# Eight consecutive tokens per partition in the load of x, and the attention's weights loaded in the same stage

## The chip, the core and the metric

The kernel runs on one core of a Trainium2 chip. The metric is the device time of one execution in microseconds (us). The engines' names in the profile are PE (TensorE, matrix products and transposes), ACT (ScalarE), DVE (VectorE), POOL (GpSimd) and SP (SyncE, which here issues all DMA transfers).

## What is computed

The input x has 4 images of 96 x 96 tokens with 128 channels, in float32. Four layers follow one another, each added to x after a group norm of it; only the first concerns the change:

```
x = x + _L0_conv_ref(_gn(x), W_qkv, b_qkv, W_proj, b_proj)      # window attention
x = x + _L1_conv_ref(_gn(x), w, b, gamma, beta)                 # grouped convolution, batch norm
x = x + _L2_conv_ref(_gn(x), ...)                               # convolution stack
x = x + _L3_conv_ref(_gn(x), ...)                               # convolution stack

def _gn(v, G=32, eps=1e-05):
    g = v.reshape(B_, H_, W_, G, C_ // G)
    m = jnp.mean(g, axis=(1, 2, 4), keepdims=True)
    s = jnp.var(g, axis=(1, 2, 4), keepdims=True)
    return ((g - m) / jnp.sqrt(s + eps)).reshape(v.shape)
```

In DRAM x lies token after token, 128 channels (512 B) each. The kernel wants it with the channels across the 128 partitions.

## The kernel before

The program is a row of stages. Each stage is a block in which every engine has its own hand-written list of instructions, ordered among engines by semaphores; all engines meet at a barrier at a block's end. The first three stages are `load_stage`, `group_norm_stage` and `attention_stage`. x stays in SBUF all the time as `sh.x` (`x_res` in the profile): 128 partitions of 36,864 tokens.

`load_stage` (L158 to L211) brings x in and turns it. It works by spans of 1024 tokens (512 KB), 36 in all, and by chunks of half a span, 512 tokens, one PSUM bank. A loop of 12 rounds of three spans runs on each engine:

- SP (L175) waits until the ring's buffer `raw[:, i]` has been turned (semaphore `turned`) and issues the transfer of a span into it. The ring has three buffers. Partition p receives tokens p, 128 + p, 256 + p and so on of the span: eight pieces of 512 B. Before the loop it issues the constants (L171), which hold the identity matrix for the transposes.
- PE (L189) waits for the span to land and for a free bank (`kept`), and makes four transposes of 128 x 128 for each chunk. Six of the eight banks are used.
- ACT (L201) copies the bank to `sh.x`, 512 elements in a row. The compiler puts an activation-table load at the head of the loop's body, so one runs in each round.
- DVE (L210) computes `bn_stats` of the chunk for the group norm.

`group_norm_stage` (L229) aggregates the statistics and makes scale and shift for each image with a short chain of small DVE operations.

`attention_stage` (L310) begins with the transfers of its weights (L361 to L363: `at_w` 384 KB, `at_bias` 3 KB, `at_tables` 160 KB), all on the semaphore `w_in`. ACT, DVE and PE each wait for it (48, all three) before anything else. POOL meanwhile sets the buffers `v_bd` (L388, three) and `k_bd` (L390, two) to zero; ACT waits for the first three (`zeroed`), SP for all five before its first transfer of k (L372). PE's first product (L590) makes the bias of the output, DVE adds to it (`at_b_out`, L521), ACT normalises the first 256 tokens (`at_xn`, L441), and then PE's `project_in` (L605) starts the pipeline of 144 steps.

Of the kernel before, what the change touches and what calls it, by code (L numbers as in the profile page):

```python
# [19 lines left out]
ACT = mybir.ActivationFunctionType  # L20
AX = mybir.AxisListType

P = 128
SIDE = 96
IMG = SIDE * SIDE
BANK = 512
# [16 lines left out]
C_ID, C_GAVG = 0, 128  # L43
# [111 lines left out]
CHUNKS = 2 * LOAD_RING  # L155


def load_stage(sh, x_dram, const_dram):  # L158
    nc = sh.nc
    rounds = sh.tokens // (LOAD_RING * LOAD_T * P)  # L160
    with ExitStack() as ctx:
        raw = sh.sb(ctx, "load_raw", [P, LOAD_RING, LOAD_T, P])
        const_in = sh.sem("load_const_in")
        raw_in = [sh.sem(f"load_raw_in{i}") for i in range(LOAD_RING)]
        turned, kept, counted = sh.sem("load_turned"), sh.sem("load_kept"), sh.sem("load_counted")
        x_v = x_dram.rearrange("(g i t p) c -> p i t g c", i=LOAD_RING, t=LOAD_T, p=P)
        block = ctx.enter_context(nc.Block())

        @block.sync
        def _(sp):  # L170
            sp.dma_start(sh.const[:, :], const_dram).then_inc(const_in, 16)  # L171
            with sp.Fori(0, rounds) as g:
                for i in range(LOAD_RING):
                    sp.wait_ge(turned, g * CHUNKS + 2 * i + 2)
                    sp.dma_start(raw[:, i], x_v[:, i, :, bass.ds(g, 1), :].rearrange("p t g c -> p (t g) c"))\  # L175
                        .then_inc(raw_in[i], 16)

        @block.tensor
        def _(pe):
            pe.sem_inc(turned, CHUNKS)  # L180
            pe.wait_ge(const_in, 16)
            with pe.Fori(0, rounds) as g:
                for n in range(CHUNKS):
                    i, half = n // 2, n % 2
                    if half == 0:
                        pe.wait_ge(raw_in[i], g * 16 + 16)
                    pe.wait_ge(kept, g * CHUNKS + n + 1)
                    for t in range(4):
                        last = nc.tensor.transpose(  # L189
                            sh.bank[n][:, t * P:(t + 1) * P], raw[:, i, 4 * half + t, :],  # L190
                            sh.const[:, C_ID:C_ID + P])
                    last.then_inc(turned, 1)

        @block.scalar
        def _(act):
            act.sem_inc(kept, CHUNKS)
            with act.Fori(0, rounds) as g:
                for n in range(CHUNKS):
                    chunk = g * CHUNKS + n
                    act.wait_ge(turned, chunk + 1 + CHUNKS)  # L200
                    nc.scalar.activation(sh.x[:, bass.ds(chunk * BANK, BANK)], sh.bank[n][:, :],  # L201
                                         ACT.Copy).then_inc(kept, 1)

        @block.vector
        def _(dve):
            with dve.Fori(0, rounds) as g:
                for n in range(CHUNKS):
                    chunk = g * CHUNKS + n
                    dve.wait_ge(kept, chunk + 1 + CHUNKS)
                    nc.vector.bn_stats(sh.stats[:, bass.ds(chunk * 6, 6)],  # L210
                                       sh.x[:, bass.ds(chunk * BANK, BANK)]).then_inc(counted, 1)  # L211

# [97 lines left out]
def attention_stage(sh, w_dram, b_dram, tables_dram):  # L310
    nc, B = sh.nc, sh.images
    with ExitStack() as ctx:

        w = sh.sb(ctx, "at_w", [P, 6 * P])
        tables = sh.sb(ctx, "at_tables", [P, T_END])
        bias = sh.sb(ctx, "at_bias", [P, 6])
# [20 lines left out]
            "w_in", "bv_done", "b_out", "zeroed", "xn", "v", "k",  # L337
# [21 lines left out]
        @block.sync  # L359
        def _(sp):  # L360
            sp.dma_start(w[:, :], w_dram).then_inc(s["w_in"], 16)  # L361
            sp.dma_start(bias[:, :], b_dram).then_inc(s["w_in"], 16)
            sp.dma_start(tables[:, :], tables_dram).then_inc(s["w_in"], 16)  # L363
            sp.wait_ge(s["zeroed"], 5)

            def spread(q, i):

                sp.wait_ge(s["k_r"], q + 1)
                if not is_prologue(q):
                    sp.wait_ge(s["scores"], q - 1)  # L370
# [12 lines left out]
            sp.wait_ge(kbd_in[1], 64 * (last_step // 2))  # L383
# [48 lines left out]
        def _(act):  # L432
            act.wait_ge(s["w_in"], 48)
# [84 lines left out]
        def _(dve):  # L518
            dve.wait_ge(s["w_in"], 48)
# [67 lines left out]
        def _(pe):  # L587
            pe.wait_ge(s["w_in"], 48)

# [847 lines left out]
def program(nc, x, const, at_w, at_b, at_tables, c1_w, c1_b, bn, w2, w3, out):  # L1437
    images = x.shape[0] // IMG
    with ExitStack() as ctx:
# [3 lines left out]
        with ExitStack() as resident:  # L1443
            sh.x = sh.sb(resident, "x_res", [P, sh.tokens])
            load_stage(sh, x, const)
            group_norm_stage(sh, "gn0", IMG // BANK)
            attention_stage(sh, at_w, at_b, at_tables)
# [87 lines left out]
```

## Time and profile before

| | us |
|---|---|
| median of 3 runs | 2451.2 (2449.58 to 2453.36) |
| the profiled execution | 2451.15 |
| its span, first to last instruction | 2449.3 |
| end of the load stage (DVE's last statistics) | 85.67 |
| start of the attention's `project_in` on PE | 97.91 |

The profile is of one execution. A line of the timeline gives start, length, engine, program line, operation, output <- inputs, how many, and in brackets the idle time before it and what ended it. SPq is SP's queue of issues, PEld PE's loading of weights. "Landing" is the time from the issue of a transfer to its arrival. The whole program's shares of busy time (PE 83%, DVE 69%) say little of the load stage, where the limits are others; it is read from its own stretch.

### The profile page before, as it was taken

What the parts mean: (1) busy time and instruction counts of PE and PEld (TensorE: products, weight loads), DVE (VectorE), ACT (ScalarE), POOL (GpSimd) and SP (SyncE); (2) the same over time, 40 slices, a digit from 0 to 9 for tenths busy, and PEclk for the clock granted to TensorE, in tenths of its full rate; (3) what the DMA queues carried; (4) which work ended last, traced back from release to release, by engine and by line L of the source; (5) the groups of instructions that cost most, each with busy time, mean ns of one, the idle gap of its engine ahead of it and who ended that gap; (6) DMA issues with size and microseconds to landing.
All of it is one profiled execution on the core that took longest, in us unless ns stands there. A gap on an engine that the chain in (4) does not pass through costs nothing. (4 is left out here: it accounts for less than half of the span.)

```text
span 2449.3 us, 74821 instructions
## 1 busy us (share of the span) xinstructions
PE 2036.9 (83%) x30446; PEld 1076.8 (44%) x30446; DVE 1683.8 (69%) x3438; ACT 1168.9 (48%) x2597; POOL 1079.8 (44%) x1227
## 2 busy tenths in 40 slices
PE   6699889988998899859992049999996499999996
PEld 5455555555555555535551013444442133333332
DVE  4589999999899989942225955666664455566553
ACT  6576667666676667622223414444432044333330
POOL 0377777776777777759304723222210131111100
PEclk8899999999999999969996569999999599999997
DMA  8300000000000000002225931444434224444444
GB/s 230 102 24 24 21 21 22 24 21 19 24 22 21 21 24 21 21 10 90 99 98 221 393 131 50 134 133 142 140 110 140 92 62 107 127 126 127 118 99 109
DMA packets 240572, 215.47 MB, mean 88 GB/s; under 512 B 123248, under 2 KB 228464, under 8 KB 238192
## 3 DMA queue, kind: packets, MB, share of 16 engines
q1 hardware_dynamic: 240240, 210.77, 28.3%
q8 instruction: 241, 3.95, 0.7%
q14 instruction: 91, 0.75, 0.1%
HBM read 78.29 MB, written 75.50 MB: 63 GB/s over the span
## 5 line engine op out<-in xcount | busy, mean ns | idle before, releaser
L1181 POOL TENSOR_SCALAR l_x<-l_x,l_scale,l_shift 128x384 f32<-128x384 f32 x192 | 155.4, 810 | 600.5 <-PE banks L1408 600.5
L423 POOL TENSOR_TENSOR at_prob<-at_prob,at_inv 128x512 f32<-128x512 f32 x288 | 294.2, 1042 | 116.6 <-DVE at_inv L563 111.4
L489 ACT ACTIVATE at_prob<-at_prob 128x512 f32<-128x512 f32 x288 | 181.9, 632 | 306.2 <-DVE at_prob L553 306.2
L1371 PE MATMUL banks<-l_a,l_taps 128*32 128x384 f32 x3456 | 310.9, 490 | 8.4 <-ACT l_r L1231 8.4
L1386 PE MATMUL banks<-l_above,l_taps 128*32 128x384 f32 x1728 | 310.2, 492 | 2.8 <-ACT l_above L1245 1.8
L1386 PE MATMUL banks<-l_below,l_taps 128*32 128x384 f32 x1728 | 308.9, 492 | 0.0
L605 PE MATMUL banks<-at_xn,at_w 128*64 128x256 f32 x2336 | 286.0, 387 | 1.8 <-ACT at_xn L441 1.4
L1241 ACT ACTIVATE l_above<-l_below 96x384 f32<-96x384 f32 x144 | 75.5, 524 | 414.8 <-DVE l_below L1314 414.8
L1314 DVE SCALAR_TENSOR_TENSOR l_below<-banks,l_b,l_old 128x384 f32<-128x384 f32 x144 | 89.0, 618 | 217.7 <-PE banks L1386 187.7
L1300 DVE COPY l_old<-l_a 32x384 f32<-32x384 f32 x576 | 208.4, 362 | 26.1 <-ACT l_a L1218 14.9
L644 PE MATMUL banks<-const,at_prob 128*128 128x128 f32 x1152 | 184.0, 287 | 50.1 <-POOL at_prob L423 47.1
L404 POOL TENSOR_TENSOR at_turn<-at_turn,at_tables 128x256 f32<-128x256 f32 x292 | 215.3, 758 | 1.0 <-ACT at_turn L460 0.9
L802 PE MATMUL banks<-x_res,c_w 32*32 32x380 f32 (+2 forms) x6912 | 194.7, 491 | 14.9 <-issue 8.2
L1408 PE MATMUL banks<-l_x,l_m_b 128*32 128x384 f32 x1536 | 169.7, 510 | 33.4 <-DMA l_x<-x_mid 19.9
L1371 PEld LDWEIGHTS banks<-l_a,l_taps 128*32 128x32 f32 x3456 | 120.0, 110 | 175.8 <-issue 175.8
L605 PEld LDWEIGHTS banks<-at_xn,at_w 128*64 128x64 f32 x2336 | 155.4, 137 | 90.6 <-issue 25.1
L561 DVE TENSOR_REDUCE at_total<-at_prob 128x8 f32<-128x512 f32 x288 | 188.1, 653 | 0.0
L1419 PE MATMUL banks<-l_rows,l_m 128*32 128x384 f32 x1536 | 168.3, 506 | 21.1 <-DMA l_rows<-l_r 11.4
L1218 ACT ACTIVATE l_a<-banks,l_bias 128x384 f32<-128x384 f32 x192 | 112.0, 583 | 153.8 <-PE banks L1408 104.9
L1386 PEld LDWEIGHTS banks<-l_above,l_taps 128*32 128x32 f32 x1728 | 110.3, 110 | 166.0 <-issue 161.2
L550 DVE TENSOR_REDUCE at_top<-banks 128x8 f32<-128x512 f32 x240 | 163.9, 683 | 25.2 <-PE banks L633 24.8
L553 DVE TENSOR_TENSOR at_prob<-banks,at_top 128x512 f32<-128x512 f32 x240 | 166.0, 692 | 8.2
(142 smaller groups left out, 3616.4 us busy)
## 6 DMA issues: line engine op xcount, KB each, us to landing
l_x<-x_mid SPq DMA_DIRECT2D x48, 768.0 KB, 4.4
l_rows<-l_r SPq DMA_DIRECT2D x768, 48.0 KB, 2.0
at_k_bd<-at_k SPq DMA_DIRECT2D x584, 32.0 KB, 1.8
load_raw<-in_x SPq DMA_DIRECT2D x36, 512.0 KB, 4.8
y<-c_y SPq DMA_DIRECT2D x96, 192.0 KB
bn_y<-y SPq DMA_DIRECT2D x8, 2304.0 KB, 11.0
x_mid<-x_res SPq DMA_DIRECT2D x8, 2304.0 KB, 15.6
x_mid<-l_x SPq DMA_DIRECT2D x24, 768.0 KB, 3.7
```

Of the source, the lines that this page charges most:

```text
L404: last = nc.gpsimd.tensor_tensor(grid, grid, tables[:, at:at + WIN].unsqueeze(1).broadcast_to([P, 4, WIN]), ALU.mult)
L423: nc.gpsimd.tensor_tensor(prob[i][p][:, :, :], prob[i][p][:, :, :], inv[i][p][:, :].unsqueeze(2).broadcast_to([P, HEADS, WIN]), ALU.mult). ...
L489: nc.scalar.activation(prob[j % 2][p][:, :, :], prob[j % 2][p][:, :, :], ACT.Exp).then_inc(s["exped"], 1)
L561: nc.vector.reduce_sum(total[p][:, :], prob[i][p][:, :, :], AX.X).then_inc(s["summed"], 1)
L605: last = nc.tensor.matmul(out[part, :], w[:, m * P + P // 2 * half:m * P + P // 2 * (half + 1)], xn[i][:, :], start=True, stop=True)
L644: last = nc.tensor.transpose(ps_t[p][:, hp * P:(hp + 1) * P], prob[i][p][:, 2 * hp:2 * hp + 2, :].rearrange("p h m -> p (h m)"), sh.const[ ...
L802: last = nc.tensor.matmul(out[:, r0:r1, c0:c1], w[quarter(r), dy + 1, dx + 1, :], image[quarter(r), top + r0 + dy:top + r1 + dy, c0 + dx:c ...
L1300: last = nc.vector.tensor_copy(grid(old[q][block_rows(i), k % OLD_RING[q], :]), a[block_rows(q), k % A_RING, 1 + i:1 + i + 3 * TR + 1:TR, ...
L1371: last = nc.tensor.matmul(grid(acc(k)[block_rows(c), :]), e[:, dy + 1, dx, :], a[:, k % A_RING, rows_, dx:dx + SIDE], start=(dy, dx) == TA ...
L1386: last = nc.tensor.matmul(grid(acc(k)[block_rows(c), :]), d[:, i, dx, block_rows(c)], of[i][:, groups(k), dx:dx + SIDE], start=False, stop ...
L1408: last = nc.tensor.matmul(ps_a[block_rows(c), :], m1_b[:, t // TILES, block_rows(c)], x_tile(t), start=True, stop=True)
L1419: last = nc.tensor.matmul(grid(ps_f[block_rows(c), :]), m3[:, block_rows(c)], rows[:, k % ROWS_RING, i:i + TR, :], start=True, stop=True)
```

## The change

Three things are done.

1. In the load, partition p of a span receives the tokens 8p to 8p + 7, which lie one behind the other in DRAM: one piece of 4 KB. The four transposes of a chunk then give tokens that are eight apart, so ACT's copy sorts them: it reads the bank by token (step 128 elements) and writes runs of four tokens with a step of eight into `sh.x`. A chunk fills half of every group of eight tokens, so DVE waits for both chunks of a span before it takes statistics of either half. The layout of `sh.x` is the same as before.
2. The loops are written out, and all eight banks are used.
3. `at_w`, `at_bias` and `at_tables` are allocated beside `sh.x` and are issued by SP in the load stage, behind the last span. SP waits for them at the stage's end, and the attention's three waits for `w_in` are gone.

The diff, cut to its core:

```
-        x_v = x_dram.rearrange("(g i t p) c -> p i t g c", i=LOAD_RING, t=LOAD_T, p=P)
+        x_v = x_dram.rearrange("(g p t) c -> p g (t c)", t=LOAD_T, p=P)
...
         @block.sync
-            sp.dma_start(sh.const[:, :], const_dram).then_inc(const_in, 16)
-            with sp.Fori(0, rounds) as g:
-                for i in range(LOAD_RING):
-                    sp.wait_ge(turned, g * CHUNKS + 2 * i + 2)
-                    sp.dma_start(raw[:, i], x_v[:, i, :, bass.ds(g, 1), :].rearrange("p t g c -> p (t g) c"))\
-                        .then_inc(raw_in[i], 16)
+            for n, (tile, dram) in enumerate(first_drams):
+                if n == 1:
+                    for g in range(spans):
+                        i = g % LOAD_RING
+                        if g >= LOAD_RING:
+                            sp.wait_ge(turned, 2 * (g - LOAD_RING + 1))
+                        sp.dma_start(raw[:, i].rearrange("p t c -> p (t c)"), x_v[:, g, :]).then_inc(raw_in[i], 16)
+                sp.dma_start(tile[:, :], dram).then_inc(late_in if n else const_in, 16)
+            sp.wait_ge(late_in, 16 * (len(first_drams) - 1))
...
         @block.tensor
+            for n in range(2 * spans):
+                g, half = n // 2, n % 2
+                if half == 0:
+                    pe.wait_ge(raw_in[g % LOAD_RING], 16 * (g // LOAD_RING + 1))
+                wait(pe, kept, n - 7)
+                for t in range(4):
+                    last = nc.tensor.transpose(sh.bank[n % 8][:, t * P:(t + 1) * P],
+                                               raw[:, g % LOAD_RING, 4 * half + t, :], sh.const[:, C_ID:C_ID + P])
...
         @block.scalar
-                    nc.scalar.activation(sh.x[:, bass.ds(chunk * BANK, BANK)], sh.bank[n][:, :],
-                                         ACT.Copy).then_inc(kept, 1)
+                out = sh.x[:, g * LOAD_SPAN:(g + 1) * LOAD_SPAN].rearrange("p (n t) -> p n t", t=LOAD_T)
+                nc.scalar.activation(out[:, :, 4 * half:4 * half + 4],
+                                     sh.bank[n % 8].rearrange("p (t n) -> p n t", t=4), ACT.Copy).then_inc(kept, 1)
...
         @block.vector
-                    dve.wait_ge(kept, chunk + 1 + CHUNKS)
+                dve.wait_ge(kept, n // 2 * 2 + 2)
...
 def attention_stage
-            sp.dma_start(w[:, :], w_dram).then_inc(s["w_in"], 16)
-            sp.dma_start(bias[:, :], b_dram).then_inc(s["w_in"], 16)
-            sp.dma_start(tables[:, :], tables_dram).then_inc(s["w_in"], 16)
...
-            act.wait_ge(s["w_in"], 48)
...
-            dve.wait_ge(s["w_in"], 48)
...
-            pe.wait_ge(s["w_in"], 48)
```

SP in the load stage and at the start of the attention, before (ISA and REGISTER_ALU are the loop's arithmetic; the rows from L172 to the branch run twelve times):

```order
L171 DMA const<-in_const 128x608
L172 UNCONDITIONAL_BRANCH
L172 ISA
L175 ISA [waits load_turned]
L175 DMA load_raw<-in_x 128x8x128
L174 REGISTER_ALU
```

SP behind that loop, before, at the end of the load (L161) and at the start of the attention:

```order
L161 UNCONDITIONAL_BRANCH
L359 UNCONDITIONAL_BRANCH [waits barrier_Pool_Activation_PE_DVE_SP_release]
L361 DMA at_w<-in_at_w 128x768
L362 DMA at_bias<-in_at_b 128x6
L363 DMA at_tables<-in_at_tables 128x320
```

SP in the changed kernel, the whole load stage:

```order
L178 DMA const<-in_const 128x608
L177 DMA load_raw<-in_x 128x1024 x3
L177 DMA load_raw<-in_x 128x1024 [waits load_turned] x33
L178 DMA at_w<-in_at_w 128x768
L178 DMA at_bias<-in_at_b 128x6
L178 DMA at_tables<-in_at_tables 128x320
L161 UNCONDITIONAL_BRANCH [waits load_late_in]
L350 UNCONDITIONAL_BRANCH [waits barrier_Pool_Activation_PE_DVE_SP_release]
```

The three transfers of weights moved from behind the barrier of the attention to behind the last span, and the wait for them is at the end of the load stage.

ACT at the head of the load's loop, before:

```order
L201 ISA [waits load_turned]
L201 ACT_TABLE_LOAD
L201 ACTIVATE x_res<-banks 128x512
L200 REGISTER_ALU
L201 ISA [waits load_turned]
L201 ACTIVATE x_res<-banks 128x512
```

ACT in the changed kernel, up to the attention's first operation:

```order
L200 ACT_TABLE_LOAD
L200 ACTIVATE x_res<-banks 128x128x4 [waits load_turned] x72
L161 UNCONDITIONAL_BRANCH
L240 UNCONDITIONAL_BRANCH [waits barrier_Pool_Activation_PE_DVE_SP_release]
L243 ACT_TABLE_LOAD
L243 ACTIVATE gn_t<-gn_t 128x4 [waits gn0_asked]
L224 UNCONDITIONAL_BRANCH
L419 UNCONDITIONAL_BRANCH [waits barrier_Pool_Activation_PE_DVE_SP_release]
L428 ACTIVATE at_xn<-x_res,gshift,gscale 128x256 [waits at_zeroed]
```

The table load left the loop and stands once, and the copy has a pattern of three dimensions; the attention's first operation waits for POOL's memsets alone, where it waited for `at_w_in` too.

## Rows read from the trace of the kernel before

**Rows 1.** The page's 40 slices of the span: DMA busy share in tenths, and rate.

```profile
DMA  8300000000000000002225931444434224444444
GB/s 230 102 24 24 21 21 22 24 21 19 24 22 21 21 24 21 21 10 90 99 98 221 393 131 50 134 133 142 140 110 140 92 62 107 127 126 127 118 99 109
```

**Rows 2.** Waits, first 86 us: waiter <- releaser: us in total, times, longest.

```profile
DVE stats L210 <- ACT x_res L201: 39.2, 22, 10.5
PE banks L189 <- DMA load_raw<-in_x: 28.2, 22, 7.2
...
PE banks L189 <- ACT x_res L201: 2.4, 2, 1.6
...
SPq L175 <- PE banks L189: 50.6, 32, 3.5
```

**Rows 3.** Timeline of the load stage: its start, the table loads, its end.

```profile
0.75 0.40 SPq L171 DMA_DIRECT2D const<-in_const  x1
1.53 77.27 SPq L175 DMA_DIRECT2D load_raw<-in_x  x36
...
7.17 5.38 PE L189 MATMUL banks<-const,load_raw 128*128 128x128 f32 x24 [7.17 <-DMA load_raw<-in_x]
8.39 1.28 ACT L201 ACT_TABLE_LOAD   x1 [8.39 <-PE banks L189]
...
79.53 1.28 ACT L201 ACT_TABLE_LOAD   x1 [0.54 <-PE banks L189]
...
82.75 1.09 PE L189 MATMUL banks<-const,load_raw 128*128 128x128 f32 x8 [0.95 <-DMA load_raw<-in_x]
...
84.38 1.29 DVE L210 BATCH_NORM_STATS2 stats<-x_res  x2 [0.31 <-ACT x_res L201]
```

**Rows 4.** The instructions of L175: times to landing.

```profile
DMA to landing us min/median/max: 3.9/4.8/7.5
```

**Rows 5.** DMA of 10 to 80 us, and single issues elsewhere: KB each, us to landing.

```profile
DMA packets 33368, 16.82 MB, mean 240 GB/s; under 512 B 512, under 2 KB 33368, under 8 KB 33368
...
q1 hardware_dynamic: 33368, 16.82, 86.0%
...
at_w<-in_at_w SPq DMA_DIRECT2D x1, 384.0 KB, 2.9
...
l_x<-x_mid SPq DMA_DIRECT2D x1, 768.0 KB, 4.1
```

**Rows 6.** Windows: each engine's busy time, then PE clock, DMA share, GB/s.

```profile
3.00:8.00 5.00, 0.83 (x4) 0.84 (x5) 0.00 (x0) 0.00 (x0) 0.00 (x0) 1.00 1.01 280
...
1340.00:1380.00 40.00, 0.00 (x0) 0.00 (x0) 39.59 (x62) 20.50 (x22) 31.63 (x16) 0.50 1.01 418
```

**Rows 7.** Eight transposes in the timeline, and the clock in windows like those above.

```profile
22.09 1.09 PE L189 MATMUL banks<-const,load_raw 128*128 128x128 f32 x8 [1.34 <-DMA load_raw<-in_x]
...
50.32 1.96 PE L189 MATMUL banks<-const,load_raw 128*128 128x128 f32 x8 [1.65 <-DMA load_raw<-in_x]
...
22.00:24.00 2.00, 1.09 (x8) 0.86 (x8) 1.34 (x3) 1.96 (x4) 0.00 (x0) 1.00 1.00 295
...
52.00:54.00 2.00, 1.28 (x7) 1.01 (x6) 1.39 (x2) 0.76 (x2) 0.00 (x0) 0.50 0.92 242
```

**Rows 8.** Six evictions and six statistics in a row, and groups by form.

```profile
35.70 3.09 ACT L201 ACTIVATE x_res<-banks 128x512 f32 x6
36.47 3.66 DVE L210 BATCH_NORM_STATS2 stats<-x_res  x6 [2.95 <-ACT x_res L201]
...
L472 ACT ACTIVATE at_o<-banks 128x128 f32<-128x128 f32 x240 | 55.7, 302 | 0.0
...
L201 ACT ACTIVATE x_res<-banks 128x512 f32 x72 | 38.8, 599 | 10.8 <-PE banks L189 10.3
...
L201 ACT ACT_TABLE_LOAD x12 | 15.4, 1283 | 19.6 <-PE banks L189 19.6
...
L475 ACT ACTIVATE at_o<-banks 128x32 f32<-128x32 f32 x48 | 10.9, 235 | 0.0
```

**Rows 9.** Timeline at the start of the attention.

```profile
93.14 0.35 SPq L361 DMA_DIRECT2D at_w<-in_at_w  x1
93.15 1.45 POOL L388 MEMSET at_v_bd<- 128x512 f32 x3 [92.70 <-POOLq L231]
...
94.53 1.84 POOL L390 MEMSET at_k_bd<- 128x1024 f32 x2
97.00 0.50 PEld L590 LDWEIGHTS banks<-at_bias,at_w 128*128 128x128 f32 x2 [6.13 <-DMA at_tables<-in_at_tables]
...
97.16 0.60 ACT L441 ACTIVATE at_xn<-x_res,gshift,gscale 128x256 f32<-128x256 f32 x1 [5.71 <-DMA at_tables<-in_at_tables]
...
97.91 3.68 PE L605 MATMUL banks<-at_xn,at_w 128*64 128x256 f32 x16 [0.33 <-DVE at_b_out L521]
...
100.89 0.72 POOL L397 TENSOR_TENSOR at_k<-at_turn 128x256 f32<-128x256 f32 x1 [4.52 <-DVE at_turn L531]
```

More of the change, by code:

```diff
@@ L178, in _ @@
+            sp.wait_ge(late_in, 16 * (len(first_drams) - 1))
         @block.tensor
         def _(pe):
-            pe.sem_inc(turned, CHUNKS)
             pe.wait_ge(const_in, 16)
[L182 to L192, printed above, removed]
+            for n in range(2 * spans):
[6 more added lines that the diff above has]
+                                               raw[:, g % LOAD_RING, 4 * half + t, :], sh.const[:, C_ID:C_ID + P])
+                last.then_inc(turned, 1)
@@ L194, in _ @@
         @block.scalar
         def _(act):
[L196 to L200, printed above, removed]
-                    nc.scalar.activation(sh.x[:, bass.ds(chunk * BANK, BANK)], sh.bank[n][:, :],
-                                         ACT.Copy).then_inc(kept, 1)
+            for n in range(2 * spans):
+                g, half = n // 2, n % 2
+                act.wait_ge(turned, n + 1)
+                out = sh.x[:, g * LOAD_SPAN:(g + 1) * LOAD_SPAN].rearrange("p (n t) -> p n t", t=LOAD_T)
+                nc.scalar.activation(out[:, :, 4 * half:4 * half + 4],
+                                     sh.bank[n % 8].rearrange("p (t n) -> p n t", t=4), ACT.Copy).then_inc(kept, 1)
@@ L204, in _ @@
         @block.vector
         def _(dve):
-            with dve.Fori(0, rounds) as g:
-                for n in range(CHUNKS):
-                    chunk = g * CHUNKS + n
-                    dve.wait_ge(kept, chunk + 1 + CHUNKS)
-                    nc.vector.bn_stats(sh.stats[:, bass.ds(chunk * 6, 6)],
-                                       sh.x[:, bass.ds(chunk * BANK, BANK)]).then_inc(counted, 1)
+            for n in range(2 * spans):
+                dve.wait_ge(kept, n // 2 * 2 + 2)
+                nc.vector.bn_stats(sh.stats[:, n * 6:(n + 1) * 6], sh.x[:, n * BANK:(n + 1) * BANK]).then_inc(counted, 1)
@@ L307, in tile_before, with attention_stage @@
         return self.b * TILES + (self.r - 1) * 4 + 1 + i
-def attention_stage(sh, w_dram, b_dram, tables_dram):
+def attention_stage(sh, weights):
     nc, B = sh.nc, sh.images
     with ExitStack() as ctx:
-        w = sh.sb(ctx, "at_w", [P, 6 * P])
-        tables = sh.sb(ctx, "at_tables", [P, T_END])
-        bias = sh.sb(ctx, "at_bias", [P, 6])
+        w, bias, tables = weights
         b_out = sh.sb(ctx, "at_b_out", [P, 1])
@@ L336, in attention_stage @@
         s = {n: sh.sem(f"at_{n}") for n in (
-            "w_in", "bv_done", "b_out", "zeroed", "xn", "v", "k",
+            "bv_done", "b_out", "zeroed", "xn", "v", "k",
             "qk", "k_turned", "q_kept", "q_turned",
@@ L1444, in program @@
             sh.x = sh.sb(resident, "x_res", [P, sh.tokens])
-            load_stage(sh, x, const)
+            at_weights = (sh.sb(resident, "at_w", [P, 6 * P]), sh.sb(resident, "at_bias", [P, 6]),
+                          sh.sb(resident, "at_tables", [P, T_END]))
+            load_stage(sh, x, ((sh.const, const), *zip(at_weights, (at_w, at_b, at_tables))))
             group_norm_stage(sh, "gn0", IMG // BANK)
-            attention_stage(sh, at_w, at_b, at_tables)
+            attention_stage(sh, at_weights)
             sh.recycle()
```

8 lines of the change are left out of this document (4 added, 4 removed).

## Prediction

> **What bounds the kernel now.** I read the page's slices first, then the waits of the first 86 us, then the timeline of that stretch. The slices show that DMA is the fullest resource in the first slice and a half and near nothing in the attention behind it [rows 1]; the change touches only this beginning. The waits say who is late in it: PE stands 28.2 us for `load_raw` to land and only 2.4 us for ACT to free a bank, and SP stands 50.6 us for PE to free a buffer [rows 2]. So the stage is a ring: SP issues a span of 512 KB, it lands, PE turns it in eight transposes, the buffer is free, SP issues again; three spans are under way. The ACT table load, which stands at the head of each loop round, is a good clock for it: the first is at 8.39 us and the twelfth at 79.53 us, so a round of three spans takes 71.14/11 = 6.47 us, or 2.16 us a span [rows 3]. PE's first transpose is at 7.17 us, and the last span's first one at 82.75 us: 75.6 us for 35 spans, again 2.16 us each [rows 3]. The stage ends with DVE's last statistics at 84.38 + 1.29 = 85.67 us [rows 3].
>
> What is a cycle of 6.47 us made of? The median time from issue to landing is 4.8 us, the shortest 3.9 us [rows 4]; the other 1.67 us is PE's eight transposes (1.09 us warm, 1.96 us cold [rows 7]) and the hand-over back to SP. The DMA engines are busy at a share of 0.86 [rows 5]: near their limit, but not on it, so the latency of a transfer counts as well as its rate. The other engines have room. ACT takes 3.09 us for six evictions and DVE 3.66 us for six statistics [rows 8]; with the first one's length taken off, that is 0.49 us and 0.60 us from one to the next, or 35 us and 43 us for all 72.
>
> **Long rows in the transfer: the main term.** Before, a span is 1024 pieces of 512 B: nearly every packet of the stage is under 2 KB [rows 5]. Now a partition takes eight consecutive tokens, 4 KB in one piece, and the span is 128 pieces. With 512 B pieces and full engines (share 1.01) the rate is 280 GB/s, so a span costs 1.87 us of all sixteen; where 18 KB rows are moved the share is also 1.01 and the rate is 418 GB/s, so a span would cost 1.25 us [rows 6]. 4 KB lies between. For the latency of a lone transfer with long rows I have 384 KB in 2.9 us (3 KB rows) and 768 KB in 4.1 us (6 KB rows) [rows 5]; 512 KB is a third of the way, 3.3 us, against the 3.9 us of the shortest now: 0.6 us less. What a transfer waits behind the others is 4.8 - 3.9 = 0.9 us now, and I let it shrink with the engines' time, 0.9 x 1.25/1.87 = 0.6 us: 0.3 us less. So landing goes from 4.8 to 3.9 us, and the cycle from 6.47 to 5.57 us.
>
> **The loop written out** takes away register arithmetic and branches between a landing and PE's first transpose, and eleven of the twelve table loads of 1.28 us on ACT [rows 8]. The trace bounds the first: from nothing, since PE waits for data there, to some tenths a round; I take 0.07 us, which makes the cycle 5.5 us. The table loads I cost at nothing: 11 x 1.28 = 14 us of ACT, but PE's wait for ACT is 2.4 us in the whole stage [rows 2], and ACT itself idles 19.6 us before the table loads and 10.8 us before evictions [rows 8]. Eight banks in place of six work on the same 2.4 us, so also nothing. If that cover is gone, in a cycle of 4.7 us, the removal is what keeps ACT at 3 x 2 x 0.49 = 2.9 us and out of the way; DVE then needs 3.6 us.
>
> Sum over the steady part: 35 spans x (6.47 - 5.5)/3 = **11.3 us less**. The ends of the cycle are 4.7 us (lone landing 3.3, warm PE 1.09, hand-over 0.3) and 6.1 us (landing 0.4 us better and nothing else), that is 20.7 and 4.3 us less.
>
> The Trainium skill, page "DMA: Bandwidth & Descriptors", section Specifications, puts the smallest transfer for line rate at 512 B. By that rule the longer rows gain nothing, and this term would be about 2 us and not 11.3. The trace disagrees in the two windows of the sentence above on 280 and 418 GB/s, though those differ in direction too (the second also stores), so I keep the rule as a rival.
>
> **The start.** Constants (304 KB) are issued at 0.75 us and the first span at 1.53 us, yet PE starts at 7.17 us [rows 3]. Together they are 816 KB, a little more than the 768 KB that lands in 4.1 us, so with long rows I expect about 0.75 + 4.5 = 5.3 us: **1.9 us less**; ends 0.6 (the lone gain) and 2.2 us.
>
> **The end.** DVE now waits for both halves of a span before the first of its two statistics, since each half fills four of every eight tokens. On the last span this puts one more statistics behind the last eviction: **0.6 us more** [rows 8]. In the middle it costs nothing, since DVE waits for ACT 39.2 us [rows 2]. The 547 KB of weights are issued right behind the last span, without a wait, and SP then stands until they have landed. The last span needs about 3.5 us from its landing to DVE's end (82.75 to 85.67, and 0.6); the weights need 547 KB at 280 to 418 GB/s, 1.3 to 2.0 us, behind it. They are hidden by about 1.5 us; nothing else is queued behind SP's wait but the barrier.
>
> **ACT's pattern.** The eviction now reads a bank with a step of 128 elements and writes runs of four with a step of eight. The trace has no such operation. Nearest is the attention's `at_o`, which reads pairs 64 elements apart and writes pairs: 302 ns for 128 elements and 235 ns for 32, or 0.7 ns an element, where the plain eviction has 599 ns for 512, less than 0.8 ns for each beyond those 128 [rows 8]. So I take 0.6 us as before, from one to the next 0.49 us; upper bound in the rivals.
>
> The Trainium skill, page "SBUF — State Buffer", section Specifications, gives SBUF lines of 16 B and PSUM lines of 8 B, and says a crossing to a new line without a second hit costs. The writes here fill a 16 B line each, but every read of a bank goes to a new PSUM line; the `at_o` rows, which cross lines every second element in PSUM and in SBUF, show no such price.
>
> **Weights during the load.** Before, at_w, at_bias and at_tables are issued at 93.14 us, behind a barrier; PE's first matmul waits for them until 97.00 us, ACT's first `at_xn` until 97.16 us, and project_in starts at 97.91 us [rows 9]. Without that wait the next to be late is POOL: ACT also waits for the three memsets of v_bd, done at 93.15 + 1.45 = 94.60 us [rows 9]. `at_xn` then starts at about 94.7, ends at 95.3, and PE follows at 95.4 us (the bias product and `at_b_out`, some 1 us, are done by then): **2.5 us less**. SP's wait for five memsets (96.37 us) is in front of the first k transfer, issued only after POOL's first rotation at 100.89 us (98.4 us then), so it hides. Ends: 1.5 us (PE is cold here either way, and its phase may cost 1 us) and 3.2 us.
>
> **Sum.** 11.3 + 1.9 - 0.6 + 2.5 = 15.1 us. The profiled execution took 2451.15 us, with a span of 2449.3; its time is the median of the runs (2451.2) to a tenth. 2451.15 - 15.1 = 2436.0 us.
>
> **Rivals.** *Row length doesn't matter* (0.14): the engines stay at 1.87 us a span, only the waits get shorter; for it speaks that the engines are at a share of 0.86 already and that the faster window moves other data. The cycle stays at 6.3 us: 35 x 0.17/3 = 2 us, no gain at the start, then -0.6 and +2.5: 3.9 us, 2447 us. The 512 B rule of the Trainium skill named above gives this case. *All terms at their good end* (0.22): the transfers don't queue, and PE, less idle, is granted the full clock more often. Now it changes between 1.00 and 0.50 within the stage, and eight transposes cost 1.09 or 1.96 us [rows 7]. Cycle 4.7 us: 20.7 + 1.9 - 0.6 + 2.5 = 24.5 us, 2426.7 us. *Cold PE* is the other way round: at the low clock a span is about 1.75 us of PE, three 5.25 us, so PE all cold would nearly become the bound, with a cycle near 6: 35 x 0.47/3 + 3.8 = 9 us, 2442 us; for it, gaps remain after each span (0.06). *The weights' gain fails* (0.05), if something other than them holds ACT or PE: 2438.5 us. *Slower: ACT becomes the bound through the strided read* (0.04). The stage after would run 7 us plus 72 times ACT's pitch; it is as long as now, with 2.5 us from the weights set off, at (88.2 - 7)/72 = 1.13 us, more than twice today's 0.49. At three times, 1.47 us, it is 7 + 106 = 113 us, 25 us more than those 88.2: 2476 us. Against it stand the `at_o` rows. The line rule of the Trainium skill named above is this one.
>
> **How the numbers follow.** The forecast, cycle 5.2 to 5.8 us, has 0.49, with 2432 to 2440 us as its own range. To hold 8 in 10 the range takes in the good end and most of the poor one: 2424 to 2446 us. This kernel's measurement tells about 0.2%, 4.9 us, from no change. Faster by more: forecast, good end, cold PE, failed weights and part of the first rival, 0.89; within: the rest of it, 0.07; slower: 0.04.
>
> **What would show it.** Right: spans 1.8 us apart, landing near 3.9 us, first transpose near 5.3 us, DVE's end near 73 us; ACTIVATE of the load still 0.6 us; one table load; no wait at attention's first matmul, and 2.5 us less from group norm's end to project_in. Wrong: a landing near 4.6 us (row length doesn't count), ACT above 0.6 us, SP last at the stage's barrier behind the weights, or a change behind 110 us that none of these terms explains.

## The result

| | before | changed |
|---|---|---|
| median of 13 runs each, us | 2451.03 (2447.91 to 2454.73) | 2443.79 (2440.63 to 2448.55) |
| ratio, 95% interval | | 0.9971 (0.9962 to 0.9979) |
| the profiled execution, us | 2451.15 | 2445.47 |
| its span | 2449.3 | 2443.7 |

The change brings 7.2 us by the medians. The forecast was 15.1 us, so the direction was right and the size twice too large; 2443.8 lies in the range, but on its poor side. A second set of 11 runs of the changed kernel (below, after_again) gave 2439.41 against 2450.13, a ratio of 0.9964 (0.9953 to 0.9974).

The profile after, the rows that answer to [rows 1]; the first is the granted clock:

```profile
PEclk8899999999999999969996569999998599999997
DMA  7200000000000000002226932444434224444434
GB/s 256 80 24 23 22 21 22 23 21 21 24 21 22 21 23 23 21 10 99 97 96 234 394 112 53 135 140 135 140 109 137 95 61 111 127 128 120 119 95 111
```

Waits of the first 80 us (waiter, releaser, us in total, times, longest), as in [rows 2], with SP's:

```profile
DVE stats L207 <- ACT x_res L200: 33.1, 27, 8.1
...
PE banks L190 <- DMA load_raw<-in_x: 27.4, 24, 5.5
...
SPq L177 <- PE banks L190: 56.7, 33, 4.9
SPq L161 <- DMA at_tables<-in_at_tables: 3.6, 1, 3.6
SPq L161 <- PEq L161: 3.5, 1, 3.5
```

PE still waits 27.4 us for spans to land, hardly less than the 28.2 us of [rows 2]. ACT no longer holds PE at all. SP waits for the last weights, but then as long again for the barrier: the weights are hidden.

Timeline of the load stage's start and end (answers to [rows 3]), with the time to landing of L177 ([rows 4]):

```profile
0.73 1.28 ACT L200 ACT_TABLE_LOAD   x1 [0.73 <-PEq L1515]
...
5.50 4.74 PE L190 MATMUL banks<-const,load_raw 128*128 128x128 f32 x24 [5.50 <-DMA load_raw<-in_x]
...
71.72 5.38 PE L190 MATMUL banks<-const,load_raw 128*128 128x128 f32 x24 [1.44 <-DMA load_raw<-in_x]
...
77.76 1.29 DVE L207 BATCH_NORM_STATS2 stats<-x_res 128x6 f32<-128x512 f32 x2 [0.42 <-ACT x_res L200]
...
DMA to landing us min/median/max: 3.4/4.5/6.0
```

The load ends at 77.76 + 1.29 = 79.05 us, where it ended at 85.67: 6.6 us of the forecast 12.6. In windows (columns as in [rows 6]) of the steady part, the changed kernel and, below it, the kernel before:

```profile
8.00:70.00 62.00, 41.41 (x253) 34.58 (x252) 40.68 (x64) 34.95 (x64) 0.00 (x0) 0.86 0.81 263
...
10.00:82.00 72.00, 49.10 (x268) 40.39 (x267) 42.30 (x67) 50.60 (x80) 0.00 (x0) 0.79 0.86 240
```

A span is 0.524 MB, so at 263 GB/s one comes every 1.99 us, where one came every 2.16 to 2.18 us. All the windows below are read this way. A cycle of the ring of three is 3 x 1.99 = 5.97 us: less than 6.47, but not 5.5. And the engines got idler (0.81 after 0.86), not fuller.

Timeline at the start of the attention (answers to [rows 9]), up to the first exponential (L476):

```profile
86.53 1.45 POOL L376 MEMSET at_v_bd<- 128x512 f32 x3 [86.09 <-POOLq L224]
...
86.57 0.56 PE L574 MATMUL banks<-at_bias,at_w 128*128 128x1 f32 x2 [2.24 <-PEq L224]
...
88.17 0.60 ACT L428 ACTIVATE at_xn<-x_res,gshift,gscale 128x256 f32<-128x256 f32 x1 [3.35 <-POOL at_v_bd L376]
...
88.92 3.68 PE L589 MATMUL banks<-at_xn,at_w 128*64 128x256 f32 x16 [1.79 <-ACT at_xn L428]
...
94.01 3.68 PE L589 MATMUL banks<-at_xn,at_w 128*64 128x256 f32 x16 [1.41 <-ACT at_xn L428]
...
101.21 0.63 ACT L476 ACTIVATE at_prob<-at_prob 128x512 f32<-128x512 f32 x1
```

project_in starts 9.87 us after the load's end, before it was 97.91 - 85.67 = 12.24 us: 2.4 us, as forecast, and POOL is the one that is late now, as forecast. But the second group of sixteen products also takes 3.68 us, where it took 1.95 us before:

```profile
103.02 1.95 PE L605 MATMUL banks<-at_xn,at_w 128*64 128x256 f32 x16 [1.43 <-ACT at_xn L441]
...
108.44 0.63 ACT L489 ACTIVATE at_prob<-at_prob 128x512 f32<-128x512 f32 x1
```

The first exponential comes 101.21 - 79.05 = 22.16 us after the load's end and came 108.44 - 85.67 = 22.77 us after it. Of the 2.4 us, 0.6 us are left in this execution. At that point the changed kernel is 7.2 us ahead; in the profiled executions it ends 5.6 us ahead, in the medians 7.2. I take what lies between for chance: see the last section.

### The profile page after: what moved, and what is told of

It is laid out like the page before. It is cut to its first block and busy times, and to the rows that moved or that the text cites. A ratio compares the mean times of both kernels' runs of the same rounds, so it can differ in the third digit from the quotient of the medians.

```text
span 2443.7 us, 74199 instructions
## 1 busy us (share of the span) xinstructions
PE 2036.0 (83%) x30446; PEld 1077.4 (44%) x30446; DVE 1682.8 (69%) x3438; ACT 1155.0 (47%) x2586; POOL 1079.1 (44%) x1227
## 5 line engine op out<-in xcount | busy, mean ns | idle before, releaser
L476 ACT ACTIVATE at_prob<-at_prob 128x512 f32<-128x512 f32 x288 | 181.9, 632 | 307.0 <-DVE at_prob L539 306.9
L786 PE MATMUL banks<-x_res,c_w 32*32 32x380 f32 (+3 forms) x6912 | 195.6, 492 | 16.8 <-issue 9.9
```

What stands on the lines that cost most here:

```text
L476: nc.scalar.activation(prob[j % 2][p][:, :, :], prob[j % 2][p][:, :, :], ACT.Exp).then_inc(s["exped"], 1)
L786: last = nc.tensor.matmul(out[:, r0:r1, c0:c1], w[quarter(r), dy + 1, dx + 1, :], image[quarter(r), top + r0 + dy:top + r1 + dy, c0 + dx:c ...
```

## Experiments

All but rows4k_loop start from the changed kernel. "Load's end" is the end of DVE's last statistics of the stage, "to exp" the time from there to the attention's first exponential, both from the timeline; us a span is from the rate in a window of the steady part. The ratio is to the runs of the kernel before on the same chip; it needn't be the quotient of the two medians beside it.

| kernel | us a span | load's end | to exp | median | before, same chip | ratio (95%) |
|---|---|---|---|---|---|---|
| before | 2.18 | 85.67 | 22.77 | 2451.03 | | |
| changed | 1.99 | 79.05 | 22.16 | 2443.79 | 2451.03 | 0.9971 (0.9962, 0.9979) |
| after_again | 2.01 | 79.64 | 20.80 | 2439.41 | 2450.13 | 0.9964 (0.9953, 0.9974) |
| rows512 | 2.15 | 83.61 | 20.95 | 2446.41 | 2449.05 | 0.9994 (0.9980, 1.0008) |
| rows4k_loop | 2.05 | 80.01 | 24.43 | 2446.62 | 2452.09 | 0.9977 (0.9966, 0.9988) |
| weights_back | 2.08 | 80.48 | 23.11 | 2443.80 | 2449.05 | 0.9981 (0.9969, 0.9994) |
| warm | 1.95 | 77.20 | 19.53 | 2445.46 | 2449.05 | 0.9988 (0.9976, 1.0000) |
| pe_warm3 | 1.99 | 77.44 | 20.47 | 2438.66 | 2450.13 | 0.9956 (0.9942, 0.9970) |
| split2 | 1.94 | 77.06 | 21.95 | 2441.51 | 2450.13 | 0.9977 (0.9962, 0.9992) |
| ring4 | 1.62 | 65.61 | 21.03 | 2434.55 | 2452.09 | 0.9925 (0.9908, 0.9943) |
| ring6_rows512 | 1.81 | 72.95 | 22.11 | 2438.89 | 2452.09 | 0.9948 (0.9929, 0.9966) |
| ring6 | 1.28 | 54.72 | 22.14 | 2417.72 | 2449.05 | 0.9875 (0.9850, 0.9899) |
| ring6_warm | 1.32 | 55.51 | 21.28 | 2423.69 | 2452.09 | 0.9874 (0.9855, 0.9893) |

The load stage of the changed kernel, with nothing changed in it, ended at 79.05, 79.64 and (in warm) 77.20 us, at 1.95 to 2.01 us a span, so a stage time is good to about 1.5 us and a total is not good for less than about 3 us. Among these three the order follows the granted clock in the window of 8 to 70 us: 0.86, 0.83 and 0.94, at 263, 261 and 269 GB/s. The row of warm:

```profile
8.00:70.00 62.00, 38.38 (x256) 31.57 (x254) 41.44 (x65) 35.38 (x65) 0.00 (x0) 0.94 0.82 269
```

### rows512: the long rows undone

```
-        x_v = x_dram.rearrange("(g p t) c -> p g (t c)", t=LOAD_T, p=P)
+        x_v = x_dram.rearrange("(g t p) c -> p g t c", t=LOAD_T, p=P)
...
+                nc.scalar.activation(sh.x[:, n * BANK:(n + 1) * BANK], sh.bank[n % 8], ACT.Copy).then_inc(kept, 1)
```

> The changed kernel with one part undone: a partition again receives eight pieces of 512 B, tokens 128 apart, and ACT copies a bank in a row; written-out loops, eight banks and early weights stay. Theory (the row length made the steady gain): spans are 2.10 to 2.16 us apart instead of 1.99, landing back to a median of 4.8 us, the load ends at 83 to 85.5 us instead of 79.05, the whole is 4.5 to 6 us slower than the changed kernel, that is 1 to 3 us faster than before. Rival (the written-out loops and the missing table loads made it): spans stay at 2.0 us, the load ends near 79 to 80 us, the time stays at 2444.

Measured: 244 GB/s, 2.15 us a span, landing back to a median of 4.8 us, load's end 83.61 us. The theory holds: with three buffers the long rows are worth 4 to 6 us of the stage. The total, 2446.41 us, is 2.6 us below before by the medians, but its ratio, 0.9994, can't be told from no change; its interval begins, at 0.9980, where that of the changed kernel ends. PE starts at 5.75 us and not at 7.17, though this kernel has the rows of before. In the steady part the written-out loop shows nothing: 2.15 us a span, where before has 2.16 to 2.18.

```profile
5.75 5.39 PE L190 MATMUL banks<-const,load_raw 128*128 128x128 f32 x24 [5.75 <-DMA load_raw<-in_x]
...
8.00:78.00 70.00, 45.33 (x263) 37.46 (x261) 42.35 (x67) 37.60 (x67) 0.00 (x0) 0.85 0.87 244
```

### rows4k_loop: the long rows alone, in the old loop

```
-        x_v = x_dram.rearrange("(g i t p) c -> p i t g c", i=LOAD_RING, t=LOAD_T, p=P)
+        x_v = x_dram.rearrange("(g i p t) c -> p i g (t c)", i=LOAD_RING, t=LOAD_T, p=P)
...
+                    nc.scalar.activation(out[:, :, 4 * half:4 * half + 4],
+                                         sh.bank[n].rearrange("p (t n) -> p n t", t=4), ACT.Copy).then_inc(kept, 1)
...
-                    dve.wait_ge(kept, chunk + 1 + CHUNKS)
+                    dve.wait_ge(kept, g * CHUNKS + n // 2 * 2 + 2 + CHUNKS)
```

> The kernel before with one part of the change alone: 4 KB rows, ACT's sorting copy and DVE's wait for both halves, in the old loops, six banks, three buffers, weights in the attention. Theory (row length makes the steady gain, the written-out loop the earlier start): spans 1.98 to 2.05 us apart, first transpose still near 7 us, load's end at 79.5 to 82 us, 2444 to 2447 in all. Rival (the two need each other, since the table load and the loop's arithmetic eat what the transfer gives): 2.1 us or more a span, the end at 84 us or later.

Measured: 256 GB/s, 2.05 us a span, load's end 80.01 us. The rows alone bring 5.7 us, table loads and loop arithmetic in place:

```profile
8.00:75.00 67.00, 44.58 (x272) 38.08 (x271) 41.41 (x66) 50.37 (x78) 0.00 (x0) 0.85 0.79 256
```

The twelve table loads cost at most little: PE waited for ACT 5.8 us in all (4 times), where it was 2.4 us before, and the load ends within 1 us of the changed kernel's. PE's first transpose is at 6.07 us, where near 7 was expected. The kernels with the written-out loop have it at 5.2 to 6.2 us (6.16 in weights_back), so long rows alone and the loop alone (rows512) each give most of the earlier start, and how it splits stays open.

### ring6 and ring4: more spans under way

```
-LOAD_RING = 3
+LOAD_RING = 6
```

> The changed kernel with six buffers in the ring of spans instead of three, nothing else. Theory (latency round the ring is the bound: landing, turning and the hand-over, and the engines idle a fifth of the time): the profile shows 263 GB/s at a DMA share of 0.81, so 325 GB/s at a full share, 1.61 us a span; spans come 1.6 to 1.7 us apart instead of 1.99, the load ends at 66 to 69 us instead of 79, and the whole is 10 to 13 us faster than the changed kernel, about 2432. Rival (PE at its low clock is the bound, 1.71 us a span where cold, and the other limits follow close): 1.85 us or more, the load ends at 74 us or later.

> The changed kernel with four buffers. Theory (each span's cycle is latency plus turning, and is divided by the number of buffers until the engines are full): with three it is 3 x 1.99 = 5.97 us; with four the transfers queue a little longer, 6.0 to 6.4 us a cycle, 1.5 to 1.6 us a span, the load ends at 61 to 65 us, granted clock mostly 1.00. Rival (something other than the number in flight set the pace, and six buffers removed it by hiding stray slow transfers): 1.8 us or more a span.

The steady windows of ring6 and of ring4, and their times to landing:

```profile
8.00:50.00 42.00, 35.34 (x261) 28.11 (x259) 40.56 (x65) 34.90 (x65) 0.00 (x0) 1.00 1.03 410
...
DMA to landing us min/median/max: 4.0/6.5/8.6
```

```profile
8.00:60.00 52.00, 36.90 (x268) 29.63 (x267) 42.09 (x67) 36.14 (x67) 0.00 (x0) 1.00 0.93 324
...
DMA to landing us min/median/max: 4.1/5.2/6.9
```

The cycle, number of buffers times us a span, is 5.97 us with three, 4 x 1.62 = 6.5 us with four and 6 x 1.28 = 7.7 us with six. With four it is a little above what was expected, and the load ends at 65.61 us, just behind the expected 61 to 65: each added span lengthens the wait in the queue, but by much less than it adds. With six the share is 1.03, and landing takes 6.5 us, but the next span lands close behind. DVE, busy 40.56 of 42 us, is the next bound: ten of its statistics take 6.41 us, 1.28 us a span, just the pace at which the transfers come. More buffers could bring little.

```profile
48.31 6.41 DVE L207 BATCH_NORM_STATS2 stats<-x_res 128x6 f32<-128x512 f32 x10
```

The granted clock is 1.00 in both windows: the rival of a cold PE falls. The stage is 24.3 us shorter than the changed kernel's, and the whole 31 us shorter than before. Six buffers were even faster than expected, because 325 GB/s, worked out from the changed kernel's share, was no ceiling: see the last section.

### ring6_rows512: short rows in a deep ring

> Six buffers as in ring6, but rows of 512 B as in rows512. It asks what the row length is worth once the latency round the ring is hidden. Theory (with a full queue the engines' rate decides, and it depends on the row): the first 5 us of the kernel before show 280 GB/s at a full share with 512 B pieces, so 1.8 to 1.87 us a span against 1.32 in ring6; the load ends at 71 to 74 us, 2434 to 2438 in all. Rival (the depth of the ring alone made ring6 fast, the row length counts little): spans 1.4 us or less apart, the end near 56 us.

```profile
8.00:68.00 60.00, 36.63 (x264) 28.90 (x264) 42.37 (x66) 35.99 (x67) 0.00 (x0) 1.00 1.15 290
...
L177 SPq DMA_DIRECT2D load_raw<-in_x x36: 415/1736/2737, 1.2 to 62.5; - x36
DMA to landing us min/median/max: 4.4/7.4/8.5
```

Measured: 1.81 us a span, load's end 72.95 us, as the theory has it; the total, 2438.89 us, is just above the expected 2434 to 2438. With six spans under way 512 B pieces give 290 GB/s and 4 KB pieces 410. SP needed 1736 ns (median) to issue one span here, 368 ns in rows512 and 328 ns in ring6: with short rows the issue is held back too. Whether the engines or what feeds them sets the 1.81 us this run doesn't separate. Either way the length of the rows is worth 18.2 us of the stage with six buffers (72.95 - 54.72) and 4 to 6 us with three; the forecast of 11 us was of a gain that the ring of three doesn't let through. The Trainium skill, page "DMA: Bandwidth & Descriptors", section Specifications, puts the smallest transfer for line rate at 512 B; these two windows disagree, by 290 against 410 GB/s.

### pe_warm3: is it PE's low clock?

```
+                if half:
+                    for _ in range(4):
+                        nc.tensor.transpose(sh.bank[7][:, 0:P], sh.const[:, C_ID:C_ID + P],
+                                            sh.const[:, C_ID:C_ID + P])
```

> The changed kernel (three buffers) with four extra transposes of the identity behind each span's eight, into the eighth bank, which nobody reads; the real ones rotate over seven. Nothing is left out. It asks what part of the cycle of 5.97 us is PE's low clock. Theory: 14 of 36 spans were turned at the low clock and took 0.87 us longer each, 0.34 us a span on the mean; with PE busier the clock stays at 1.00, the cycle falls by that to 5.6 us, spans come 1.87 us apart, the load ends 3 to 4 us earlier, near 75.5 us. Rival (the extra work delays PE as much as the clock gives, or the landing takes the time over): 1.95 us or more a span.

```profile
8.00:70.00 62.00, 48.38 (x383) 42.98 (x383) 41.17 (x64) 34.28 (x64) 0.00 (x0) 1.00 0.81 264
...
DMA to landing us min/median/max: 3.4/4.6/6.7
```

The clock is 1.00 where it was 0.86, and the rate is 264 GB/s where it was 263. The theory, as stated, falls: spans come 1.99 us apart and not 1.87. That doesn't make the low clock free. The four extra transposes (0.44 us a span), or landing, up from 4.5 to 4.6 us, may take what the clock gives; this run doesn't separate the two. Without extra work in the load, warm had the clock at 0.94 and 1.95 us a span, and split2 0.92 and 1.94, so the clock may be worth some hundredths of a us a span, or a faster load keeps PE warmer; no run tells which. It doesn't explain the forecast's miss: even at 0.94 the cycle is 3 x 1.95 = 5.85 us and not 5.5, and in the changed kernel the part of the cycle outside landing, which holds PE's work, is 1.47 us, less than the 1.6 us forecast. The 1.6 us by which the stage ends earlier are within what the stage varies by; the last three spans, turned cold in the changed kernel, are the place where they could come from.

### split2: does each transfer cost the engines something?

```
-                        sp.dma_start(raw[:, i].rearrange("p t c -> p (t c)"), x_v[:, g, :]).then_inc(raw_in[i], 16)
+                        for h in range(2):
+                            part = slice(4 * h * P, 4 * (h + 1) * P)
+                            sp.dma_start(raw[:, i].rearrange("p t c -> p (t c)")[:, part], x_v[:, g, part])\
+                                .then_inc(raw_in[i], 16)
```

> The changed kernel (three buffers, 1.5 MB in flight as before) with each span's transfer issued as two, of 2 KB rows and 256 KB; PE waits for both. It asks why a transfer occupies the engines for 0.81 x 1.99 = 1.61 us in the changed kernel but 1.03 x 1.32 = 1.36 us in ring6. Theory (each transfer costs each engine some 0.3 us more where the engine was empty, which hides only behind a full queue): twice as many transfers cost up to 0.3 us more of engine time a span; the share rises to 0.9 or more, spans come 2.05 to 2.2 us apart, the load ends 2 to 7 us later than 79. Rival (the engine time goes by bytes and pieces alone): 1.95 to 2.0 us a span, the end within 1.5 us of 79.

```profile
8.00:70.00 62.00, 39.08 (x255) 31.87 (x254) 41.33 (x65) 35.42 (x64) 0.00 (x0) 0.92 0.83 270
```

Measured: 1.94 us a span at a share of 0.83, so 1.61 us of the engines a span, the same as in the changed kernel, with twice the transfers and rows of 2 KB; the load ends at 77.06 us. The theory's forecast falls: there is no fixed price of 0.3 us for each transfer. A price that is paid only where an engine starts from empty isn't excluded, since the second half follows right behind the first. With 4 KB rows the engine time, share times us a span, falls as the queue gets fuller: 1.61 with three buffers, 0.93 x 1.62 = 1.51 with four, 1.03 x 1.28 = 1.32 with six. One reading is that an engine that waits for data is counted as busy, and a full queue hides that wait. But with 512 B rows the engine time rises, from 0.87 x 2.15 = 1.87 (rows512) to 1.15 x 1.81 = 2.08 us (ring6_rows512), so that reading isn't shown, and what the share counts stays open.

### weights_back and warm: the start of the attention

weights_back puts the three transfers and the three waits back. warm adds PE work in waits:

```
+def warm_up(sh, n):
+    for _ in range(n):
+        sh.nc.tensor.transpose(sh.bank[6][:, 0:P], sh.const[:, C_ID:C_ID + P], sh.const[:, C_ID:C_ID + P])
```

> The changed kernel with the weights' transfers and their three waits put back at the start of the attention. Theory: the load's end moves by less than 0.3 us, since the weights were hidden; project_in starts 12.2 us after it and not 9.9, 2.4 us later; but of these 2.4 us only about 0.6 reach the end, because the earlier start found PE at its low clock for a second group of sixteen products (3.68 us and not 1.95). The whole is 0.5 to 1 us slower than the changed kernel. Rival: the clock has no part in it, and the whole is 2.4 us slower.

> The changed kernel with 38 extra transposes of the identity on PE, into a bank that nobody reads, in the group norm's waits and in front of the first project_in: 12, 4 and 12 in the first group norm and 10 behind the attention's first product. Nothing of the computation is left out. Theory (the 1.8 us that the profile loses between project_in and the running attention are PE's low clock): the granted clock is 1.00 when project_in starts, both groups of sixteen products take 1.95 us instead of 3.68, and everything behind comes 3 to 3.5 us earlier: 2440.5. Rival (the steps are held by ACT, DVE and POOL there): under 1 us.

weights_back, the start of the attention, and then warm's:

```profile
91.92 0.60 ACT L429 ACTIVATE at_xn<-x_res,gshift,gscale 128x256 f32<-128x256 f32 x1 [5.68 <-DMA at_tables<-in_at_tables]
...
92.67 3.56 PE L592 MATMUL banks<-at_xn,at_w 128*64 128x256 f32 x16 [0.33 <-DVE at_b_out L509]
...
97.66 1.95 PE L592 MATMUL banks<-at_xn,at_w 128*64 128x256 f32 x16 [1.43 <-ACT at_xn L429]
```

```profile
86.67 1.95 PE L599 MATMUL banks<-at_xn,at_w 128*64 128x256 f32 x16 [0.61 <-ACT at_xn L437]
...
90.04 1.95 PE L599 MATMUL banks<-at_xn,at_w 128*64 128x256 f32 x16 [1.42 <-ACT at_xn L437]
...
96.73 0.63 ACT L485 ACTIVATE at_prob<-at_prob 128x512 f32<-128x512 f32 x1 [1.29 <-DVE at_prob L548]
```

weights_back: project_in starts 92.67 - 80.48 = 12.2 us after the load's end, 2.3 us more than in the changed kernel, and the first exponential at 23.11 us, only 1.0 us more. warm: both groups take 1.95 us, and the first exponential comes 19.53 us after the load's end, 2.6 us earlier than in the changed kernel, where 3 to 3.5 were expected (rival: under 1).

Is it the early start that meets the low clock? The traces of all runs without extra transposes there, read for the second group of products and the time from the load's end to the first exponential, say no:

| weights | second group at the low clock (3.5 to 3.7 us) | second group at the full clock (1.95 us) |
|---|---|---|
| early | changed 22.16, ring6_rows512 22.11, ring6 22.14, split2 21.95 | after_again 20.80, rows512 20.95, pe_warm3 20.47, ring4 21.03 |
| late | rows4k_loop 24.43 | before 22.77, weights_back 23.11 |

The clock's low stretch costs 1.3 us with early weights (means 22.09 and 20.81) and about 1.5 us with late ones, and it falls there in four of eight and in one of three executions. At the same clock the early weights bring 2.1 us (22.94 - 20.81) or 2.3 us (24.43 - 22.09). So the early weights keep nearly all of their 2.4 us; the 0.6 us above, from which the expectation of weights_back starts, came from comparing an execution with the low clock there with one without it. Against early weights at the full clock, warm's 19.53 us are 1.3 us better and not 2.6. In the totals neither kernel can be told from the changed one (0.9981 and 0.9988, intervals that overlap its own), so both statements rest on the traces; warm's total, 2445.46 us, shows nothing of its earlier exponential, and it misses the expected 2440.5. The load's end of 80.48 us in weights_back, 1.4 us later at 2.08 us a span (252 GB/s from 8 to 70 us), was not expected; it is about what the stage varies by.

### after_again

> The changed kernel once more, unaltered, for a second profile and times on the same chip as these two. Theory (the load and the start of the attention repeat, what differs between executions lies in later stages): load's end at 79 +- 1.5 us; first exponential 20.5 to 22.5 us behind it, depending on where the clock's low stretch falls; 0.9955 to 0.9985 of the kernel before. Rival (the first profile was an odd one): load's end beyond 81 or below 77 us.

Measured: load's end 79.64 us, 20.80 us to the exponential, 0.9964. The first profile was no odd one.

### ring6_warm: both together

> Six buffers and the 38 extra transposes of warm together, meant as a faster version; nothing is left out. Theory: the two gains stand in different places and add up: load's end at 55 us as in ring6, the attention's first exponential 19.5 us behind it as in warm and not 22.1, 2.6 us less than ring6's 2417.7, so about 2415. Rival (the phase of the clock eats it): the same as ring6.

Measured: 2423.69 us, where about 2415 was expected; ratio 0.9874, ring6 0.9875. To the exponential it is 21.28 us against 22.14, 0.9 us and not 2.6; the load's end was 55.51 against 54.72. The extra transposes didn't keep the first group of products at the full clock here: it took 3.07 us, in warm 1.95. The two gains don't add up to anything measurable, and ring6, the simpler one, is the version that beats both kernels: 31.3 us below before.

## Why the prediction was wrong, point by point

- **What bounds the kernel.** Right: the ring of three is the bound, landing and PE's turn in a row. ring4 and ring6 show it, and the table loads on ACT cost little if anything (rows4k_loop).
- **Long rows, a lone transfer: 3.3 us.** Right: the shortest landing is 3.4 us, against 3.9 before. Of the forecast cycle's miss of 0.47 us (5.97 for 5.5) it has 0.1.
- **Long rows, the wait behind other transfers: from 0.9 to 0.6 us.** This is the step that failed. It went to 4.5 - 3.4 = 1.1 us, so that landing took 4.5 us and not 3.9. The prediction scaled the wait with an engine time of 1.25 us, taken from a stretch with a full queue (418 GB/s). But in a ring of three the queue isn't full: a span took 0.81 x 1.99 = 1.61 us of the engines, only 14% less than the 1.87 of before. And the wait did not scale with the engine time either. Median less shortest landing is 0.9 us before and, with three buffers, 0.9 in rows512, 1.0 in rows4k_loop, 1.1 in the changed kernel and 1.2 in pe_warm3: about 1 us, whatever the rows. In all of them the share stays between 0.79 and 0.87. Since the cycle got shorter with the transfers, the engines were kept nearly as busy as before, and a transfer found others in front of it as often: this sentence is my reading and wasn't tested; the numbers are the traces'. So landing fell by 0.3 us, half of the lone gain, and not by 0.9.
- **The written-out loop in the steady part: 0.07 us a cycle.** The cycle outside landing went from 6.47 - 4.8 = 1.67 to 5.97 - 4.5 = 1.47 us, 0.2 us. That this is the loop's gain isn't shown: rows512 has the written-out loop and 3 x 2.15 - 4.8 = 1.65 us, and the load of the changed kernel alone gave 1.45 (warm) to 1.53 us (after_again). Together the steady part gave 35 x (2.16 - 1.99) = 6 us and not 11.3.
- **The start: 1.9 us.** 7.17 to 5.50 us, 1.7 us. Size right, reason open: the prediction put it down to the long rows, but with short rows and no loop it is 5.75 us (rows512), and with long rows in the old loop 6.07 us (rows4k_loop). It is one trace of the kernel before, and a start varies by up to 1 us (5.16 to 6.16).
- **The end: 0.6 us more.** 0.9 us. The last three spans were turned in a row at the low clock, 5.38 us for 24 transposes, so the last span's began near 71.72 + 2/3 x 5.38 = 75.3 us, and DVE ended 3.8 us later; before it was 85.67 - 82.75 = 2.9 us. In warm and rows512, where the last span was turned at the full clock, it is 3.1 us (77.20 - 74.11, 83.61 - 80.51): DVE's wait for both halves costs 0.2 us and not 0.6, the rest is the clock. The weights were hidden, as said.
- **ACT's pattern.** Right: 597 ns as before, see the last section.
- **Weights during the load: 2.5 us.** Right: 2.4 us at project_in, 2.1 to 2.3 us at the first exponential where the clock is alike. The prediction allowed 1 us for PE's phase of the clock; it is 1.3 to 1.5 us, and comes or stays away with or without the change.
- **Range and chances.** The measured time is near that of "cold PE" (2442) by number, but not by cause: that rival has PE at the low clock all through, the clock was 0.86, and with it at 1.00 (pe_warm3) the spans came no closer. That the time lies within the range is owed to its poor end and not to the mechanism. The first rival, that the length of rows doesn't matter, is refuted by rows512, rows4k_loop and ring6_rows512.

## What to carry to other kernels

In this ring of three, bound by latency, the faster transfer shortened its own lone time by 0.5 us and not the wait of about 1 us behind the others. Before making transfers cheaper, multiply: buffers in the ring times the size, over landing plus use. If that gives less than the engines' rate (before the change 3 x 0.524 MB in 6.47 us, 243 GB/s, where [rows 6] shows 280 with the same short rows), add buffers first; here one constant brought 24 us more, and only then did the long rows show their 18 us. A rate or an engine time from a stretch with a full queue mustn't be put into one where the queue runs empty. And two single executions mustn't be compared at one place before the granted clock there has been looked at in both.

## What the runs showed of the hardware beyond that

- **One core reads DRAM at 410 GB/s** with 4 KB rows and six spans of 512 KB under way (ring6, 42 us). The Trainium skill, page "DMA: Bandwidth & Descriptors", section Specifications, has some 358 GB/s as the limit of DRAM for one core. This run, with one core busy, is above it; the same page's section on measured bandwidth reads that figure as the share with both cores of a pair streaming, which no run here shows.
- **DMA share is no measure of what is left.** Share 0.81 at 263 GB/s seemed to promise 325 GB/s at most; six buffers gave 410 at 1.03. With 512 B rows it went up to 1.15, at 290 GB/s.
- **ACT reads a bank with a step of 128 floats, and writes runs of four with a step of eight, no slower than a plain copy**; in the row of L200 min, median and max are

```profile
L200 ACT ACTIVATE x_res<-banks x72: 592/597/605, 6.6 to 77.1; 128x512 f32<-128x512 f32 x72
```

  against a mean of 599 ns for the plain copy [rows 8]. The Trainium skill, page "SBUF — State Buffer", section Specifications (TRN2), names a price for each access to a new line, 8 B in PSUM; every read here is one, and no price shows.
- **A stage that the change doesn't touch moves by several us.** ACT's evictions of the first convolution, the same 96 instructions, run from first to last start in 195.1 us before, in 197.8 us in the changed kernel and in 191.6 us in ring6:

```profile
L761 ACT ACTIVATE c_y<-banks,c_bias,c_scale x96: 662/672/680, 1102.9 to 1298.0; 128x384 f32<-128x384 f32 x96
```

```profile
L745 ACT ACTIVATE c_y<-banks,c_bias,c_scale x96: 661/671/679, 1095.8 to 1293.6; 128x384 f32<-128x384 f32 x96
```

```profile
L745 ACT ACTIVATE c_y<-banks,c_bias,c_scale x96: 661/672/679, 1071.5 to 1263.1; 128x384 f32<-128x384 f32 x96
```

  In after_again, the changed kernel once more, they take 193.7 us (1096.5 to 1290.2), so this stage moves by 4 us between two executions of the same kernel, and the totals of one kernel also scatter by 8 us (2440.63 to 2448.55). I take the differences for chance and not for an effect of the change. Why that stage varies was not tried and stays open.
